# Two-layer attention block on 32x32 images: the small VectorE operations with two SBUF operands are written with one

**Profiler page.** How to read it: one execution, slowest core, us unless ns; L and a number is a source line. 1 busy time by engine, 2 the same in 40 slices (tenths; PEclk the granted TensorE clock), 3 DMA queues, 4 the chain that set the end, 5 groups by cost and what they waited for, 6 DMA issues and landing times.

```text
span 552.6 us, 6549 instructions; the slowest of 8 cores (550.7 to 552.6 us)
## 1 busy us (share of the span) xinstructions
PE 526.1 (95%) x2320; PEld 331.1 (60%) x2320; DVE 397.7 (72%) x567; ACT 298.7 (54%) x517; POOL 260.8 (47%) x148
## 2 busy tenths in 40 slices
PE   1889999999999999999999899999999999999997
PEld 1568757555655565554778675755575556555466
DVE  5756764877688768859784667388768876885773
ACT  2343567655854594474144845764586558546410
POOL 5640092759087809382053007456817790848000
PEclk9999999999999999999999999999999999999999
DMA  7120010100010100021010001010001000000004
GB/s 229 39 78 0 0 40 1 58 1 19 0 59 1 57 7 13 1 95 39 2 38 1 0 1 38 1 59 1 20 1 57 1 20 1 20 1 20 0 0 153
DMA packets 8960, 16.18 MB, mean 29 GB/s; under 512 B 2144, under 2 KB 5216, under 8 KB 8928
## 3 DMA queue, kind: packets, MB, share of 16 engines
q1 hardware_dynamic: 8640, 15.47, 9.1%
q10 hardware_dynamic: 288, 0.29, 0.2%
HBM read 10.51 MB, written 2.10 MB: 23 GB/s over the span
## 4 chain that ended last, share of the span: by engine, by line
PE 84%; DVE 9%; issue 3%; ACT 2%; POOL 1%; DMA 1%; POOLq 0%; ACTq 0%
PE bank L934 29%; PE bank L1096 20%; PE bank L1081 11%; PE bank L994 10%; PE bank L1086 10%; DVE mx L714 3%; DVE o_nat L857 1%; PE bank L1000 1%; PE bank L1012 1%; DVE gain L758 1%; DMA x_res<-x 1%; DVE shift L761 1%; DVE mcol L722 1%; POOL h_lo L504 1%; ACT h_hi L567 1%
## 5 line engine op out<-in xcount | busy, mean ns | idle before, releaser
L714 DVE TENSOR_REDUCE mx<-bank 128x1 f32<-128x512 f32 x256 | 164.3, 684 | 52.1 <-PE bank L994 47.9
L649 ACT ACTIVATE probs<-bank 128x512 f32<-128x512 f32 x256 | 143.5, 598 | 93.2 <-PE bank L1086 87.4
L530 POOL TENSOR_TENSOR sum_pool<-sum_pool,probs 128x1024 f32<-128x1024 f32 x68 | 161.8, 2379 | 7.3 <-ACT probs L649 2.5
L1096 PE MATMUL bank<-probs,v_sb 128*64 128x512 f32 x512 | 124.4, 605 | 0.0
L530 POOL TENSOR_TENSOR sum_pool<-sum_dve,probs 128x1024 f32<-128x1024 f32 x14 | 33.2, 2370 | 188.7 <-ACT probs L649 173.6
L1081 PE MATMUL bank<-q_hh,k_lh 128*128 128x512 f32 x256 | 107.3, 419 | 0.0
L1086 PE MATMUL bank<-q_lm,k_h 65*128 65x512 f32 x256 | 101.8, 398 | 0.0
L994 PE MATMUL bank<-k_lh,q_hh 128*128 128x512 f32 x256 | 84.2, 409 | 4.2 <-DVE mx L714 1.7
L1081 PEld LDWEIGHTS bank<-q_hh,k_lh 128*128 128x128 f32 x256 | 48.4, 189 | 40.5 <-issue 18.7
L934 PE MATMUL bank<-h_hi,w_hi 128*128 128x512 f32 x160 | 65.6, 410 | 1.8 <-DVE h_lo L776 1.8
L1096 PEld LDWEIGHTS bank<-probs,v_sb 128*64 128x64 f32 x512 | 30.9, 136 | 57.7 <-issue 30.3
(11 more groups left out here) (72 smaller groups left out, 587.1 us busy)
## 6 DMA issues: line engine op xcount, KB each, us to landing
w_stage<-weights SPq DMA_DIRECT2D x16, 512.0 KB, 3.4
recips<-dens SPq DMA_DIRECT2D x96, 32.0 KB, 1.9
y<-x_res SPq DMA_DIRECT2D x8, 256.0 KB, 2.7
x_res<-x SPq DMA_DIRECT2D x3, 512.0 KB, 9.7
x_res<-x ACTq DMA_DIRECT2D x1, 256.0 KB, 5.8
x_res<-x SPq DMA_DIRECT2D x1, 256.0 KB, 5.6
par<-params ACTq DMA_DIRECT2D x1, 28.0 KB, 7.2
```

Source lines behind the costliest of these rows:

```text
L530: gp.tensor_tensor(sum_pool[:, :], (sum_dve if first else sum_pool)[:, :], probs_of(layer, h, tile)[:, :], ALU.add).then_inc(adds_pool, 1)
L649: sc.activation(probs_of(layer, h, j)[:, half_of(n)], bank[SCORE_BANKS[g % 3]][:, :], ACT.Exp, scale=SCALE).then_inc(exps_done, 1)
L714: v.reduce_max(mx[:, t, n:n + 1], ps[:, :], axis=AX.X).then_inc(dve_drained, 1)
L1096: done = mm(o_ps[h % 2][rows_of(half), :], v_sb[:, j, h * D:(h + 1) * D], probs_of(layer, h, j)[:, half_of(half)], start=(j == 0), stop=(j ...
```

**Starting point.**

- time, median of 3 runs: 555.29 us (554.67 to 555.89)
- the profiled execution's own time: 554.37 us
- its span, slowest core: 552.6 us (the eight cores: 550.7 to 552.6)
- TensorE matmuls busy: 526.1 us, 95%
- VectorE busy: 397.7 us, 72%
- ScalarE busy: 298.7 us, 54%
- GpSimd busy: 260.8 us, 47%
- granted TensorE clock: 1.000 on the slowest core

**Reference program.**

```python
def layer(x, gamma, beta, qkv_w, qkv_b, out_w, out_b):       # x: [512, 1024] for one image
    xr = x.reshape(32, 16, 1024)                             # 32 groups of 16 channels
    mean, var = xr.mean((1, 2)), xr.var((1, 2))              # per group
    h = (x - mean) * rsqrt(var + 1e-5) * gamma + beta
    q, k, v = split(qkv_w @ h + qkv_b)                       # 8 heads of 64 channels
    attn = softmax(q.T @ k / 8)                              # [1024, 1024] per head
    out = v @ attn.T                                         # per head
    return x + out_w @ out + out_b
```

**Patch.** Four operations of VectorE that read two tensors from SBUF are written so that one tensor is read as data and the rest, if any, as per-partition scalars. The join of half maxima becomes a maximum over the last axis of mx. The group norm's spread_sq, gain and shift become operations of one column with per-partition scalars; for the shift the mean is kept with its sign turned. Order, waits and semaphores stay as they are.

```diff
-        gmean = sb("gmean", [P, KT])
+        minus_mean = sb("minus_mean", [P, KT])
...
-                    v.tensor_tensor(mcol[:, tiles], mx[:, tiles, 0], mx[:, tiles, 1], ALU.max).then_inc(maxima_made, 1)
+                    v.reduce_max(mcol[:, tiles], mx[:, tiles, :], axis=AX.X).then_inc(maxima_made, 1)
...
-                v.tensor_copy(gmean[:, kt:kt + 1], bank[O0][:, 0:1]).then_inc(groups_drained, 1)
+                v.tensor_scalar(minus_mean[:, kt:kt + 1], bank[O0][:, 0:1], -1.0, None, ALU.mult).then_inc(groups_drained, 1)
                 dve.wait_ge(diffs_made, nth + 1)
-                v.scalar_tensor_tensor(out=spread_sq[:, kt:kt + 1], in0=diff[:, kt:kt + 1], scalar=diff[:, kt:kt + 1],
-                                       in1=meanvar[:, kt, 1:2], op0=ALU.mult, op1=ALU.add).then_inc(spread_made, 1)
+                v.tensor_scalar(spread_sq[:, kt:kt + 1], diff[:, kt:kt + 1], diff[:, kt:kt + 1], meanvar[:, kt, 1:2],
+                                ALU.mult, ALU.add).then_inc(spread_made, 1)
...
-                v.tensor_tensor(gain[:, kt:kt + 1], rstd[:, kt:kt + 1], par[:, layer, GAMMA + kt:GAMMA + kt + 1],
+                v.tensor_scalar(gain[:, kt:kt + 1], rstd[:, kt:kt + 1], par[:, layer, GAMMA + kt:GAMMA + kt + 1], None,
                                 ALU.mult).then_inc(gains_made, 1)
                 dve.wait_ge(gains_made, nth + 1)
-                v.scalar_tensor_tensor(out=shift[:, kt:kt + 1], in0=gmean[:, kt:kt + 1], scalar=gain[:, kt:kt + 1],
-                                       in1=par[:, layer, BETA + kt:BETA + kt + 1], op0=ALU.mult, op1=ALU.subtract,
-                                       reverse1=True).then_inc(shifts_made, 1)
+                v.tensor_scalar(shift[:, kt:kt + 1], minus_mean[:, kt:kt + 1], gain[:, kt:kt + 1],
+                                par[:, layer, BETA + kt:BETA + kt + 1], ALU.mult, ALU.add).then_inc(shifts_made, 1)
```

**Outcome.** Faster: a run takes 2.3% less time than it did.

The changed kernel takes 542.38 us (542.17 to 542.55, 4 runs) against 555.53 us for the kernel before (554.67 to 555.89, 4 runs): 13.15 us less, a ratio of 0.9765 with a 95% interval from 0.9748 to 0.9782.

What follows compares the result with a forecast made beforehand. The prediction took TensorE to bound the kernel, busy 95% of the span. Terms of 4, 1 and 2 us sum to 7; 555.3 less 7 gives 548.3, shaded to 548.8 us, between 546.0 and 552.5.

Steps and rivals of the forecast that it cites:

- That the narrow scalar forms would not wait: Group norm and joins on VectorE: a reduction, or an operation with per-partition scalars, should not wait for GpSimd; no separate size.
- The way to the other side: Narrow scalar forms wait too, and VectorE's new timing in the heads stalls TensorE elsewhere: 556.5 us; chance of slower 0.03.
- The start of layer 0: Two gains and two shifts, 4.2 us excess, plus one more tile's gain, 1.05 us; part hidden, so 4 us stay.
- The start of layer 1: Group norm at layer 1's start: one gain of 1.26 us lies on the path, counted as 1 us.
- The heads: Joins fall from 25.7 us to about 5, but TensorE idles only some 4 us there: 2 us counted.
- only TensorE's idle time can be won back: Whole kernel: TensorE is busy 95% of the span; its idle time, about 26 us, lies mostly in the first 40 us.
- The shading of 0.5 us: Whole kernel: forecast raised from 548.3 to 548.8 us because what is pulled forward may wait elsewhere.

**Why the direction was right and the size wrong.**

**The main cause.** VectorE's tiny operations with two SBUF operands could not finish while a GpSimd operation ran. The joins of half maxima, eight numbers per partition, need 161 ns; they took a median of 680 ns and up to 2361 ns. The group norm's gains took a median of 1226 ns, and 160 at best. Written with one tensor operand the joins take 161 to 163 ns and the gains at most 214 ns. In the heads, the eight attention heads of a layer, VectorE's delay reached TensorE, which waited for the reductions behind the join to free its PSUM banks; the heads alone gave 7.5 of the 13.15 us. With the join alone changed, the kernel took 548.04 us; with the group norm's steps alone, 550.45 us; before it took 555.8 us. That the wait is one for GpSimd was shown without editing VectorE at all: with GpSimd's later adds cut from 1024 to 32 columns (which leaves out most of the softmax sums), the old join's median fell from 680 to 164 ns and the kernel took 548.64 us in one run. The Trainium skill, "SBUF — State Buffer", § Who interferes with whom, states the rule: a VectorE instruction with two SBUF inputs contends with a GpSimd instruction that reads SBUF. This trace agrees: two joins that began under GpSimd's adds in head 2, at 105.99 and 113.84 us, took 1.19 and 0.68 us and ended with the add, and as reductions, one input each, the joins never took more than 163 ns.

**That the narrow scalar forms would not wait** was right: gain, shift and spread_sq have a maximum of 275 ns in the profile after. The way to the other side, that they would wait as the wide scalar operations do and the time would be 556.5 us, did not come.

**The start of layer 0, counted at 4 us,** came near: by the traces the first join came 3.6 us earlier with the whole change and 3.0 us with the norm's steps alone. By time it is about 4 us, as the norm's steps alone took 5.35 us off, of which layer 1's start has 1.2. The prediction had no term for TensorE's clock, which may be that difference (no run isolates it): the profiled execution that it was worked out from had a mean granted clock of 1.000 on its slowest core, and the slowest cores of 13 others had 0.993 to 0.997. Part of what gain and shift gave was lost again, as the freed VectorE ran into GpSimd later: the last tile's two low parts, still with two wide SBUF operands, went from 1.28 to 3.47 us. **The start of layer 1, counted at 1 us,** gave 1.2 us.

**The heads, counted at 2 us, gave 7.5 us by the trace and 7.8 us by time.** This is the step that failed. The prediction held that only TensorE's idle time can be won back, that TensorE idles only some 4 us in the heads, and that the chain of waits gives the join just 1%; from these it counted 2 us, without working out how much of the 4. Both figures stand in the profile, but neither is what the joins cost.

- Time that the profile shows as idle is less than the time lost. Rows of the kernel before behind the first join of head 2 in layer 0, matmuls (PE) and their weight loads (PEld):

```profile
108.60 0.40 PE L1086 MATMUL bank<-q_lm,k_h 65*128 65x512 f32 x1
109.28 1.10 PE L994 MATMUL bank<-k_lh,q_hh 128*128 128x512 f32 x2 [0.28 <-DVE mx L714]
...
109.28 0.19 PEld L994 LDWEIGHTS bank<-k_lh,q_hh 128*128 128x128 f32 x1 [0.72 <-DVE mx L714]
109.88 0.19 PEld L994 LDWEIGHTS bank<-k_lh,q_hh 128*128 128x128 f32 x1 [0.41 <-DVE mx L714]
```

  Matmuls like these start 0.23 us apart when nothing holds them, and each is drawn 0.40 us long. Here one started 0.68 us behind the other and the next 0.60 us behind that, 0.82 us lost, of which the matmul rows call 0.28 us idle. The second delay shows as no idle time at all, only as a pair drawn 1.10 us long. The same matmuls after the change:

```profile
105.02 0.40 PE L1085 MATMUL bank<-q_lm,k_h 65*128 65x512 f32 x1
105.26 0.63 PE L993 MATMUL bank<-k_lh,q_hh 128*128 128x512 f32 x2
```

  That is how TensorE's busy time could fall by 4.0 us with no matmul less. The weight loads show more of it. Their idle time, and what ended most of it, before and after:

```profile
L994 PEld LDWEIGHTS bank<-k_lh,q_hh 128*128 128x128 f32 x256 | 46.9, 190 | 29.8 <-DVE mx L714 16.6
L993 PEld LDWEIGHTS bank<-k_lh,q_hh 128*128 128x128 f32 x256 | 46.7, 190 | 25.0 <-DVE mx L714 11.5
```

  They waited 16.6 us for the reductions before and 11.5 after. The Trainium skill, "Perfetto Trace Analysis", § Tensor Engine Instruction (MATMUL, LD_WEIGHTS), says that the profiler estimates where a matmul ends and does not observe it; the 0.28 us shown of 0.82 us lost agree with that.

- The join's own share of the chain was the wrong number. Between 104.66 and 109.83 us of the profile before the chain ran on VectorE alone, for 5.2 us, and the join was one link of 1.19 us among reductions and normalizations. What such a link costs is its own excess, 1.03 us, of which nearly all came back: this join, the one after it and the one after that started 7.85 and 9.27 us apart before, 7.06 and 9.06 us after, 1.0 us less, and there are six such places (heads 2, 4 and 6 of each layer), 6 of the 7.5 us. Which of the other joins gave the rest was not followed. The whole of VectorE's share was 9% of the span, and it was 2% after.

**The shading of 0.5 us, because what is pulled forward may wait elsewhere,** named a real effect; its size had no working. It did cost time in layer 0's start. In the heads it would have eaten everything had only some joins been changed: with the first joins of heads 2, 4 and 6 changed alone the kernel took 556.18 us, no change, since the second join came 0.8 us earlier and waited 0.8 us longer behind the same add. With both joins of these heads changed it took 549.49 us. The change escaped this by taking every join away from GpSimd's adds.

**What to carry to other kernels.**

Look at the minimum beside the median: an operation of eight numbers whose durations spread from 161 to 2361 ns is waiting inside its own busy time. When it waits behind a long serial engine, change all such operations on that path; one alone can bring nothing, as its gain is handed to the next one that waits for the same engine. And do not take TensorE's idle time as the most that can be won: compare the starts of matmuls with the spacing that they have where nothing holds them, and look at what the weight loads wait for.

**What the runs showed that was not expected.**

- Two changes with 0 and 0.9 us of gain alone, the first and the second joins of heads 2, 4 and 6, had 6.3 us together. The wait is fixed to the end of GpSimd's add, not to VectorE's arrival.
- The longest joins cost nothing. In head 1 of layer 0 one took 2.31 us before and 0.16 after, but from the join before it to the join behind it 17.45 us passed before and 17.46 after.
- Wide scalar operations of one SBUF tensor wait too, where the narrow ones do not. The copies of the normalized tile (128x512, SBUF to SBUF) took 5.9 us in 8 before and 8.0 us after; that they now meet GpSimd more often is the likely reason. A pair took 0.99 us where GpSimd was free and up to 2.90 us where it was not. Whether it is the width that decides was not tried.
